# Four-layer transformer: the closing norm of layers 0 to 2 moved into the next layer's attention

### What does this kernel compute?

```python
x = _layernorm(x + _L0_attn_ref(x, ...), axis=-1)
x = _layernorm(x + _L0_ffn_ref(x, ...), axis=-1)     # one expert per token, with a capacity
x = _layernorm(x + _L1_attn_ref(x, ...), axis=-1)    # softmax(-distance(q, k))
x = _layernorm(x + _L1_ffn_ref(x, ...), axis=-1)     # two experts per token
x = _layernorm(x + _L2_attn_ref(x, ...), axis=-1)    # grouped projections
x = _layernorm(x + _L2_ffn_ref(x, ...), axis=-1)     # dense, signs as weights
x = _layernorm(x + _L3_attn_ref(x, ...), axis=-1)    # causal
x = _layernorm(x + _L3_ffn_ref(x, ...), axis=-1)     # two experts per token, with a capacity
return x
```

### What was edited?

The FFNs of layers 0 to 2 end when their results are stored (layer 2: when `acc` is filled). The next attention (`attention_dist` in layer 1, `attention_small` in layers 2 and 3) gets a description of them, `last`, and for one sequence at a time, some slots ahead of `turn_x`, gathers the rows (GpSimd), adds them to x (VectorE in layer 2, GpSimd in layers 1 and 3), takes the statistics (VectorE), and computes the root and writes x (GpSimd; before, ScalarE wrote it). `turn_x` and the adding of the output bias wait for that write. In `attention_dist`, whose `join_rows` runs on GpSimd, the other new steps read as in `attention_small`. In layers 0 and 1 SyncE now waits for the stores, and GpSimd and VectorE return ahead of the gathers and the norm (`if not cap2`). Layer 3's FFN keeps its end. The routing's `row` and `weight` live on into the attention.

```diff
-def attention_small(nc, name, x_state, consts, w, scratch, scale, causal):
+def attention_small(nc, name, x_state, consts, w, scratch, scale, causal, last):
+    GET_AT, NORM_AT = X_AT - 19, X_AT - 5
+    JOIN_AT, STATS_AT = (X_AT - 8, X_AT - 7) if last["K"] else (X_AT - 15, X_AT - 10)
+    FIRST, LAST = GET_AT, SLOTS + Y_AT
...
                 def add_out_bias(b):
+                    pool.wait_ge(x_ready, TB * (b + 1))
...
+                def get_last(b, i):
+                    tile, k = divmod(i, K)
+                    after(pool, joined_x, JOINED * (b - 1))
+                    pool.indirect_dma_start(lrows[:, b % 2, tile, k, :], None, last["results"],
+                                            bass.IndirectOffsetOnAxis(ap=last["row"][:, k, TB * b + tile:TB * b + tile + 1], axis=0)).then_inc(fetched[b % 2], 16)
+                def join_acc(b):
+                    after(pool, l_steps, 4 * (b - 1))
+                    nc.gpsimd.tensor_tensor(ly[:, b % 2], last["acc"][:, TB * b:TB * (b + 1), :], x_state[:, TB * b:TB * (b + 1), :], ALU.add).then_inc(joined_x, 1)
+                def root_last(b):
+                    pool.wait_ge(l_steps, 4 * (b + 1))
+                    after(pool, x_ready, TB * (b - 1))
+                    nc.gpsimd.tensor_scalar(lveps[:, b % 2, :], lmv[:, b % 2, :, 1], EPS, None, ALU.add).then_inc(l_rooted, 1)
+                    pool.wait_ge(l_rooted, 2 * b + 1)
+                    nc.gpsimd.tensor_tensor(lrstd[:, b % 2, :], lveps[:, b % 2, :], mhalf[:], ALU.pow).then_inc(l_rooted, 1)
+                def write_last(b):
+                    pool.wait_ge(l_rooted, 2 * b + 2)
+                    for tile in range(TB):
+                        nc.gpsimd.tensor_scalar(x_state[:, TB * b + tile, :], ly[:, b % 2, tile, :], lmv[:, b % 2, tile, 0:1], lrstd[:, b % 2, tile:tile + 1],
+                                                ALU.subtract, ALU.mult).then_inc(x_ready, 1)
                 for s in range(FIRST, LAST + 4):
+                    for i in range(TB * K):
+                        if (b := at(s, GET_AT + i)) is not None:
+                            get_last(b, i)
+                    if not K and (b := at(s, JOIN_AT)) is not None:
+                        join_acc(b)
+                    if (b := at(s, NORM_AT)) is not None:
+                        root_last(b)
+                        write_last(b)
...
                 def turn_x(b):
+                    pe.wait_ge(x_ready, TB * (b + 1))
...
+                def join_rows(b):
+                    dve.wait_ge(fetched[b % 2], 16 * TB * K * (b // 2 + 1))
+                    after(dve, x_ready, TB * (b - 1))
+                    for k in range(K):
+                        after(dve, joined_x, JOINED * b + TB * k if k else 0)
+                        for tile in range(TB):
+                            nc.vector.scalar_tensor_tensor(out=ly[:, b % 2, tile, :], in0=lrows[:, b % 2, tile, k, :],
+                                                           scalar=last["weight"][:, k, TB * b + tile:TB * b + tile + 1],
+                                                           in1=ly[:, b % 2, tile, :] if k else x_state[:, TB * b + tile, :],
+                                                           op0=ALU.mult, op1=ALU.add).then_inc(joined_x, 1)
+                def stats_last(b):
+                    dve.wait_ge(joined_x, JOINED * (b + 1))
+                    after(dve, x_ready, TB * (b - 1))
+                    for tile in range(TB):
+                        nc.vector.bn_stats(lstats[:, b % 2, tile, :], ly[:, b % 2, tile, :]).then_inc(l_steps, 1)
+                    for tile in range(TB):
+                        dve.wait_ge(l_steps, 4 * b + 1 + tile)
+                        nc.vector.bn_aggr(lmv[:, b % 2, tile, :], lstats[:, b % 2, tile, :]).then_inc(l_steps, 1)
                 for s in range(FIRST, LAST + 9):
+                    if K and (b := at(s, JOIN_AT)) is not None:
+                        join_rows(b)
+                    if (b := at(s, STATS_AT)) is not None:
+                        stats_last(b)
                     if (n := head(s)) is not None:
                         row_max(n)
...
-def attention_dist(nc, name, x_state, consts, w, scratch):
+def attention_dist(nc, name, x_state, consts, w, scratch, last):
+    GET_AT, JOIN_AT, STATS_AT, NORM_AT = X_AT - 21, X_AT - 12, X_AT - 8, X_AT - 5
...
+                def join_rows(b):
+                    pool.wait_ge(fetched[b % 2], 16 * TB * (b // 2 + 1))
+                    after(pool, l_steps, 4 * (b - 1))
+                    for tile in range(TB):
+                        nc.gpsimd.tensor_scalar(ly[:, b % 2, tile, :], ly[:, b % 2, tile, :], last["weight"][:, 0, TB * b + tile:TB * b + tile + 1],
+                                                None, ALU.mult).then_inc(joined_x, 1)
+                    pool.wait_ge(joined_x, JOINED * b + TB)
+                    nc.gpsimd.tensor_tensor(ly[:, b % 2], ly[:, b % 2], x_state[:, TB * b:TB * (b + 1), :], ALU.add).then_inc(joined_x, 1)
...
-def finish_layer(nc, name, x_state, acc, fetch=None):
...
 def routed_layer(...):
+                for i in range(2):
+                    sp.wait_ge(stored[i], 16 * len(range(i, NQ, 2)))
...
+                if not cap2:
+                    return
-                for g in range(NG):
+                for g in range(NG if cap2 else 0):
                     act.wait_ge(shift_ready, g + 1)
```

More of the change, by code:

```diff
@@ L468, in attention_small @@
     SLOTS = NB * H
-    FIRST, LAST = X_AT, SLOTS + Y_AT
+    GET_AT, NORM_AT = X_AT - 19, X_AT - 5
+    JOIN_AT, STATS_AT = (X_AT - 8, X_AT - 7) if last["K"] else (X_AT - 15, X_AT - 10)
+    FIRST, LAST = GET_AT, SLOTS + Y_AT
     B0 = P if causal else SEQ
@@ L496, in attention_small @@
         veps, mhalf = sb("veps", [P, TB]), sb("mhalf", [P, TB])
+        ly, lstats, lmv = sb("ly", [P, 2, TB, P]), sb("lstats", [P, 2, TB, 6]), sb("lmv", [P, 2, TB, 2])
+        lveps, lrstd = sb("lveps", [P, 2, TB]), sb("lrstd", [P, 2, TB])
+        K = last["K"]
+        lrows = sb("lrows", [P, 2, TB, K, P]) if K else None
         psS = [ps(f"S{i}", [P, 4, P]) for i in range(2)]
@@ L510, in attention_small @@
         y_psum, xb_ready, y_steps, rooted, x_done = sem("y_psum"), sem("xb_ready"), sem("y_steps"), sem("rooted"), sem("x_done")
+        fetched, joined_x, l_steps, l_rooted, x_ready = [sem(f"fetched{i}") for i in range(2)], sem("joined_x"), sem("l_steps"), sem("l_rooted"), sem("x_ready")
         NMSTEPS = 4
+        JOINED = TB * K if K else 1
         loads = [(wqk[:], w["wqk"]), (wv[:], w["wv"]), (wo[:], w["wo"]), (bo[:], w["bo"].partition_broadcast(P))]
@@ L896, in attention_dist @@
     ON_AT, Y_AT = OT_AT + 6, OT_AT + 9
-    FIRST, LAST = X_AT, NB * H + Y_AT
+    GET_AT, JOIN_AT, STATS_AT, NORM_AT = X_AT - 21, X_AT - 12, X_AT - 8, X_AT - 5
+    FIRST, LAST = GET_AT, NB * H + Y_AT
     with ExitStack() as ctx:
@@ L939, in attention_dist @@
         y_psum, xb_ready, y_steps, rooted_var, x_done = sem("y_psum"), sem("xb_ready"), sem("y_steps"), sem("rooted_var"), sem("x_done")
+        fetched, joined_x, l_steps, l_rooted, x_ready = [sem(f"fetched{i}") for i in range(2)], sem("joined_x"), sem("l_steps"), sem("l_rooted"), sem("x_ready")
+        JOINED = TB + 1
         loads = [(wqk[:], w["wqk"]), (wv[:], w["wv"]), (wo[:], w["wo"]), (bo[:], w["bo"].partition_broadcast(P)),
@@ L1058, in root_var, with get_last @@
                     nc.gpsimd.tensor_tensor(rstd[:], veps[:], mhalf[:], ALU.pow).then_inc(rooted_var, 1)
-                for s in range(FIRST, LAST + 8):
+                def get_last(b, i):
+                    after(pool, x_ready, TB * (b - 1))
+                    pool.indirect_dma_start(ly[:, b % 2, i, :], None, last["results"],
+                                            bass.IndirectOffsetOnAxis(ap=last["row"][:, 0, TB * b + i:TB * b + i + 1], axis=0)).then_inc(fetched[b % 2], 16)
+                def join_rows(b):
[6 more added lines that the diff above has]
+                    nc.gpsimd.tensor_tensor(ly[:, b % 2], ly[:, b % 2], x_state[:, TB * b:TB * (b + 1), :], ALU.add).then_inc(joined_x, 1)
@@ L1061, in _ @@
+                for s in range(FIRST, LAST + 8):
+                    for i in range(TB):
+                        if (b := at(s, GET_AT + i)) is not None:
+                            get_last(b, i)
+                    if (b := at(s, JOIN_AT)) is not None:
+                        join_rows(b)
+                    if (b := at(s, NORM_AT)) is not None:
+                        root_last(b)
+                        write_last(b)
                     if (b := at(s, QK_AT + 3)) is not None:
@@ L1474, in routed_layer @@
-def routed_layer(nc, layer, x_state, consts, w, dram):
+def routed_layer(nc, layer, x_state, consts, w, dram, held):
     name = f"L{layer}"
@@ L1531, in routed_layer @@
         KR = 2
-        lin, odd, row = sb("lin", [P, KR, NT], I32), sb("odd", [P, KR, NT], I32), sb("row", [P, KR, NT], I32)
-        weight = sb("weight", [P, K, NT])
```

(69 more changed lines are left out.)

### Where does the old version spend its time?

One profiled execution on the slowest core, in us unless ns is written; L12 is line 12 of the kernel. 1 busy time (PEld: TensorE's weight loads), 2 busy tenths in 40 slices (PEclk: granted clock), 3 DMA queues, 4 the chain that ended last, 5 costly groups with the idle time before them and its releaser, 6 DMA issues. The chain is left out here.

```text
span 3056.8 us, 51859 instructions
## 1 busy us (share of the span) xinstructions
PE 2358.9 (77%) x17870; PEld 1661.4 (54%) x17870; DVE 1527.2 (50%) x4247; ACT 1465.3 (48%) x3592; POOL 1186.3 (39%) x1743
## 2 busy tenths in 40 slices
PE   6999999982917989882399318999796799966861
PEld 4666666652814555542399304555453577745751
DVE  3555555542126999983133325776103466640653
ACT  4666666650525999970022113777223365622321
POOL 2444444443054555423633552332001333307245
PEclk9999999995955999995699655999898699968975
DMA  3000000002213221102111113331000333111222
GB/s 130 1 1 2 1 1 1 2 1 88 66 40 97 69 64 62 56 1 106 50 50 46 44 52 99 91 95 35 7 0 6 103 100 90 47 38 52 84 66 62
DMA packets 100670, 153.37 MB, mean 50 GB/s; under 512 B 17138, under 2 KB 70276, under 8 KB 93380
## 3 DMA queue, kind: packets, MB, share of 16 engines
q1 hardware_dynamic: 88644, 128.33, 13.6%
q0 software_dynamic: 11776, 21.81, 2.4%
HBM read 99.86 MB, written 48.24 MB: 48 GB/s over the span
## 5 line engine op out<-in xcount | busy, mean ns | idle before, releaser
L830 DVE TENSOR_REDUCE A_nmax<-A_S 128x2 f32<-128x512 f32 (+1 forms) x512 | 309.1, 621 | 228.9 <-PE A_S L658 125.1
L172 POOL TENSOR_SCALAR A_prob<-A_prob,A_rinv 128x256 f32<-128x256 f32 x512 | 235.4, 478 | 355.2 <-DVE A_rinv L388 355.2
L782 ACT ACTIVATE A_PT<-A_E 128x512 f32<-128x512 f32 (+1 forms) x512 | 275.9, 546 | 166.1 <-PE A_E L675 91.3
L383 DVE TENSOR_REDUCE A_nmax<-A_S 128x2 f32<-128x512 f32 x256 | 164.8, 685 | 154.9 <-PE A_S L259 154.9
L340 ACT ACTIVATE A_prob<-A_S,A_nmax 128x256 f32<-128x256 f32 x512 | 234.7, 477 | 4.9 <-DVE A_nmax L383 4.9
L1634 POOL DMA_INDIRECT sent<-x_state,L_row x160 | 153.9, 962 | 182.2 <-DVEq L1914 134.3
L1654 POOL DMA_INDIRECT L_rows<-results,L_row x160 | 154.8, 968 | 153.8 <-DMA results<-L_ye 108.1
L1313 DVE TENSOR_SCALAR_CACHE_REDUCE A_D<-A_S 128x256 f32<-128x256 f32 x512 | 193.4, 416 | 18.6 <-PE A_S L1121 18.1
L1134 PE MATMUL A_T<-ident_sb,A_D 128*128 128x128 f32 x1024 | 162.7, 282 | 30.7 <-DVE A_PT L1319 20.6
L1641 POOL COPY L_wr<-L_w 128x1024 f32 (+1 forms) x144 | 104.2, 725 | 202.3 <-PE L_k L1729 124.6
L1319 DVE COPY A_PT<-A_T 128x512 f32<-128x512 f32 x256 | 174.8, 685 | 8.1 <-PE A_T L1134 7.3
(11 more groups left out here) (359 smaller groups left out, 5998.8 us busy)
## 6 DMA issues: line engine op xcount, KB each, us to landing
A_QS<-stack_q SPq DMA_DIRECT2D x144, 192.0 KB
A_KS<-stack_k SPq DMA_DIRECT2D x144, 192.0 KB
L_xe<-sent SPq DMA_DIRECT2D x46, 256.0 KB, 2.9
results<-L_ye SPq DMA_DIRECT2D x46, 256.0 KB, 2.0
stack_q<-A_parts SPq DMA_DIRECT2D x48, 192.0 KB, 2.1
stack_k<-A_parts SPq DMA_DIRECT2D x48, 192.0 KB, 2.3
L_w<-f_w SPq DMA_DIRECT2D x24, 256.0 KB
sent<-A_zeros SPq DMA_DIRECT2D x9, 512.0 KB
```

The source lines that it names most:

```text
L172: nc.gpsimd.tensor_scalar(prob[:, n % NP, j, t, :], prob[:, n % NP, j, t, :], rinv[:, n % NP, j, t:t + 1], 1.0, ALU.mult, ALU.mult).then_i ...
L383: nc.vector.tensor_reduce(nmax[:, n % NP, j, :], psS[n % 2][j][:], AX.X, ALU.max, negate=True).then_inc(maxed, 1)
L782: nc.scalar.activation(PT[:, n % RING, :], psE[n % 2][:, 0:BLOCKS, :].rearrange("p a b -> p (a b)"), ACT.Exp, scale=scale).then_inc(expd, 1)
L830: nc.vector.tensor_reduce(nmax[:, b % 2, :, h], view, AX.X, ALU.max, negate=True).then_inc(maxed, 1)
```

### How long did it take before?

| | us |
|---|---|
| median of 3 runs (lowest, highest) | 3052.54 (3043.22, 3072.81) |
| the profiled execution's own time | 3058.93 |
| its span in the profile | 3056.8 |
| PE, DVE, ACT, POOL busy in it | 2358.9, 1527.2, 1465.3, 1186.3 |
| mean granted clock of TensorE | 0.861 |
| gather of results (L1654), 160 of them: mean of one; issue to landing, median | 0.968; 2.5 |
| from the start of one gather to the next, end of layer 1 | 1.25 |
| adding one weighted tile on DVE (L2045), mean of one | 0.348 |
| first gather of layer 0's results starts at | 854.2 |
| layer 2's closing block: its first sum (L1458) starts, its last write of x (L1440) starts | 2339.9, 2359.1 |

### What did the forecast say?

The prediction took the closing stretches as all on the path, VectorE as nearly full in attention 1 and TensorE as pacing attention 2. Sum: -165 + 31 + 19 + 8 + 4 = -103 us, so 2950 us, between 2918 and 2988.

### Did it help?

| | before | after |
|---|---|---|
| median (lowest, highest), us | 3049.57 (3043.22, 3072.81) | 2945.16 (2939.82, 2952.64) |
| the profiled execution's own time; its span, us | 3058.93; 3056.8 | 2946.47; 2944.7 |
| busy in it: PE, DVE, ACT, POOL, us | 2358.9, 1527.2, 1465.3, 1186.3 | 2363.0, 1502.3, 1426.5, 1331.3 |
| mean granted clock of TensorE | 0.861 | 0.875 |

What follows compares the result with a forecast made beforehand.

Steps and rivals of the forecast that it cites:

- the closing stretches of layers 0 to 2: Ends of the three FFNs: TensorE does nothing in layers 0 and 1's 58 and 99 us; removing them saves 165 us.
- taken off the ends of layers 0, 1, 2: FFN ends: layer 0 gives back 52 us, layer 1 93 us, layer 2's closing block about 20 us, 165 us together.
- attention 1: start and steady state: Layer 1's attention: 12 us longer until the first x is ready, then about 1.2 us a sequence on VectorE, 19 us.
- attention 2: start and steady state: Layer 2's attention: 14 us longer start, then VectorE's bursts may hold up scores 0.5 us a sequence, 8 us in all.
- attention 3: start and steady state: Layer 3's attention: 5 us longer start, without gathers, then perhaps 4 us over the steady state.
- the 6.3 us: Ends of layers 0 and 1: the 6.3 us ahead of the next stage's first memset stay, so are subtracted from the saving.
- The first sequence needs two gathers (attention 1) or four (attention 2): Attention starts: gathers at 1.25 us each, 2.5 us to land, then sums through write before TensorE turns x; 12 and 14 us.
- 19 us more in steady attention 1: VectorE, busy 179.27 of 181.13 us, gets 0.92 us a sequence, with waiting behind GpSimd about 1.2, over 16 sequences.
- Steady attention 2: TensorE sets the pace, VectorE has a quarter free; its new 2.3 us a sequence may delay scores 0.5 us, 8 in all.
- The feared way to a slower kernel: Attentions 1 and 2: GpSimd's in-order work all shows, 195 us in place of 27, for 3118 us; chance of slower 0.02.

### Why the time came out as forecast, and three terms of the sum did not

**The main cause is the overlap.** The prediction said that the closing stretches of layers 0 to 2 lay wholly on the path, because TensorE did nothing in them (in layers 0 and 1 while GpSimd issued gathers one behind another). That held. Their stages became 58.2, 97.6 and 20.5 us shorter, 176 us, and the attentions gave back 63. With the same new instructions put in front of the attentions instead of beneath them, the kernel took 3198.6 us beside 3062.6 for the kernel before. So the work did not become cheaper (GpSimd's busy time grew by 145 us); it moved beneath work for which other engines set the pace.

The sum, term by term. A start is measured to the first norm at a sequence's end, the steady state from that norm to the last one, and what follows the last norm, up to the next stage, is given for itself:

| term | forecast, us | measured, us |
|---|---|---|
| taken off the ends of layers 0, 1, 2 | -165 | -176 |
| attention 1: start and steady state | +12 and +19 | +19.8 and -8.2; +2.1 behind the last norm |
| attention 2: start and steady state | +14 and +8 | +31.6 and +8.5; +5.3 behind the last norm |
| attention 3: start and steady state | +5 and +4 | +4.5 and -0.7 |
| other stages | 0 | +1.3 |
| sum | -103 | -112 (the two profiles); -104 (medians) |

**The ends** were 11 us larger than said. The prediction let the 6.3 us stay in which GpSimd idled, in layers 0 and 1, ahead of the next stage's first instruction; that step failed. Some 2.2 of the 6.3 us had been ScalarE's last writes of x, which go too. Before, 2.8 us passed from the end of the last result's copy to the first gather, and then the whole closing stretch with its 6.3 us; now the next stage begins 3.2 us after that copy, in both places.

**"The first sequence needs two gathers (attention 1) or four (attention 2)": right for the first x, mis-sized as a term.** TensorE turned its first x 11.2, 11.9 and 6.1 us later in attentions 1 to 3, where 12, 14 and 5 had been estimated. But in attention 2 it turns three sequences' x before it computes the first scores, and GpSimd makes them one after another: the first turn came 16.7 us into the stage in place of 4.9, and TensorE waited 7.3 and 9.5 us for the next two x, where it had waited 0.5 us each before. The first scores came 17.0 us later (46.5 us into the stage, 29.6 before), and the first norm 31.6. With the twelve gathers of these three sequences left out, the first scores came 9 us earlier than with them and attention 2 was 28 us shorter, which includes what the clock of the next paragraph did. In attention 1 the first scores came 11.9 us later but the first norm 19.8; what makes the other 8 us was not separated. In attention 3, without gathers, the start grew by 4.5 us, as estimated.

**The clock was not in the sum.** In attention 2's start TensorE's granted clock is at 0.50, 1.2 GHz of 2.4, after the idle stretch before it; it rose for good 88 us into the stage before the change and 135 us after. From the third sequence's last maxima to the fourth's it is 19.3 us in the one and 28.9 in the other. With TensorE given idle matmuls in its waits the clock rose for good at 101 us, and attention 2 lost 13.7 of its 389.8 us, with first scores no earlier. By that run, some 18 of the start's 31.6 us are the later x, and some 13 the clock. This is not the change's cost alone: another profile of the unchanged stage had the rise at 114.5 us and the same 28.9. The Trainium skill (TensorE: Matmul & The Clock Gate, "What's actually happening") says that the low level is the default and that activity releases it. The run with added matmuls agrees: 9 us into the stage it was at 1.00, where the changed kernel, without them, was at 0.50. But for ten us around the 115th of the stage after the change TensorE was busy 10.00 of 10.00 us and still at 0.50, so being busy did not bring the rise at once.

**"19 us more in steady attention 1": the sign was wrong, 8.2 us less.** The count of VectorE's new work was right, 0.89 us a sequence against 0.92. But the forecast took VectorE's other work as fixed, and its write of x was long only because of what GpSimd did beside it. The timeline of VectorE, and then of GpSimd, at one sequence's end before the change:

```profile
1035.23 2.78 DVE L1347 TENSOR_SCALAR x_state<-A_y,A_mv,A_rstd 128x128 f32<-128x128 f32 x2
```

```profile
1034.92 1.16 POOL L1033 TENSOR_TENSOR A_parts<-A_rest,A_parts 128x512 bf16<-128x512 f32 x1
1036.04 1.89 POOL L1046 TENSOR_TENSOR A_D<-A_D 128x1024 f32<-128x1024 f32 x1
```

The two writes end at 1038.01 us, just after GpSimd's second instruction, a subtraction (1037.93). After the change GpSimd's new steps shift that subtraction away, and the pair takes 1.23 us. Saved are 2 x (1432 - 653) ns, 1.56 us a sequence, spent 0.89, and the period, from one sequence's norm to the next, fell from 25.7 to 24.8. The kernel before, with only this write two slots later, had 0.59 us for the pair and a period of 24.5. So a steady state that was "full" on VectorE held 1.2 us a sequence of waiting, and ScalarE, busy 146.46 of 147.00 us there, is the next limit. The Trainium skill (Advanced Engine Details and Errata, VectorE Performance Modes) notes: "The second Vector SBUF port is shared with GPSIMD", so that GpSimd's instructions and those of VectorE that use both ports block each other. The trace agrees, 2.78 us beside GpSimd and 0.59 alone; that the port is the reason is the skill's account, no run here shows it.

**Steady attention 2** cost 0.95 us a sequence over eight or nine full periods, about 8 us as forecast. TensorE's waits for VectorE's maxima went from 1.7 us in four periods to 4.2, 0.6 of the 0.95. Attention 3 had the same period, 17.8 us, before and after; its 4 us did not come. The feared way to a slower kernel, that all of GpSimd's 5.6 and 6.6 us a sequence would show in attentions 1 and 2, did not come either: the periods changed by -0.9 and +0.95 us, with GpSimd 79% and 74% busy.

**Open:** from attention 2's last write of x to the next stage's first matmul it is 7.0 us after the change and 1.7 before, and 6.0 to 7.0 in the three runs derived from the changed kernel; behind attention 1 it is 3.1 and 1.0. This made 7 of the 63 us given back, and no run shows its cause.

The total came out near the forecast because 23 us more than said in attention 2 met 17 less in attention 1, 5 less in attention 3 and 11 more off the ends. That these cancelled is luck; that the ends lay wholly on the path is not.

### What carries over to other kernels?

A stage's tail in which the pacing engine idles is worth its whole length when its work can go, piece by piece, beneath the next stage; what comes back is the fill, and any price on each piece. Count the fill for as many pieces as the pipeline takes in before its first main step (three in attention 2), each at the length of the slowest in-order engine's whole sequence, not for the first piece alone. And before adding work to an engine that looks full, split its instructions' durations by what ran beside them: part of "full" can be waiting for another engine.

### What did the runs show of the hardware?

- VectorE's pair of 128x128 f32 writes, SBUF to SBUF, took 0.59 us alone, 1.23 us beside one of GpSimd's two-input instructions and a cast, and 2.78 us beside two two-input ones of 1.16 and 1.89 us. VectorE's first pair of weighted sums in attention 2, which has two inputs from SBUF, likewise took 1.67 us when it began beside GpSimd's splits (of f32 values into bf16 parts) and 0.61 us alone.
- GpSimd's write of one normalised 128x128 tile took 0.79 us in attention 1, VectorE's 0.34 where GpSimd did not disturb it (0.59 us for a pair, which overlaps).
- The granted clock can stay at 0.50 while TensorE is busy without a gap: 10.00 of 10.00 us in each of two windows in a row. When it rises differed by 26 us between two profiles of one and the same stage, and moved that stage by 11.8 us. Over whole executions the clock goes with the time: of 13 executions of the kernel before, the six with a mean granted clock of 0.856 to 0.859 took 3069 to 3076 us, the seven at 0.862 took 3055 to 3063.
